# The first choice's row carries the residual, the final reads get a fixed order, and ScalarE's queue stores the output

### What is the reference?

```python
x = x + attention(layernorm(x))                       # linear attention, 16 heads; the sum is called x1
h = layernorm(x1).reshape(8192, 128)
weights = softmax(h @ W_router.T + b_router)          # 8 experts
topk = the two largest weights of a token, else 0
# an expert takes its first 1280 tokens in order; a later token is dropped there
y = relu(tokens_of_e @ experts_inter[e])              # 128 -> 512
out = (y @ experts_out[e]) * weight
x = x1 + sum of out over the experts that took the token
```

### What was edited?

- The payload row grows from 144 to 153 words: x1, weights, one-hot of the first choice (FIRST), one-hot of the second (SECOND), and one row number. `chosen` is written straight into it; `pair_id` goes.
- The first choice's row in `shares` carries x1: it is first stored there by a DMA for each sequence (for dropped tokens), and in the chunks ScalarE makes `own`, x1 times the one-hot, which VectorE adds as it weighs the row. Only the second rows are set to zero.
- At the end one addition of the two rows gives the output. Sequences are read in the order FINAL, with a computed `ends` for sequence 7 too; the fifth and later reads wait for `h_made` instead of `e_made`. ScalarE's queue issues the stores.
- GpSimd waits for the scatters of chunk c-2, not c-1, behind those of chunk c.

```diff
-    PAY = D + 2 * E
+    WEIGHT, FIRST, SECOND, NUMBER = D, D + E, D + 2 * E, D + 3 * E
+    PAY = NUMBER + 1
+    FINAL = (0, 1, 2, 7, 6, 5, 3, 4)
+    share_of = shares.rearrange("(b p t k) d -> b k p t d", b=NB, p=P, k=TOP)
...
@@ SyncE
             for b in range(NB):
-                sp.dma_start(shares_v[b], zeros[:]).then_inc(zeros_stored, ON_QUEUE)
-            for e in range(2, E):
-                load_w2(e)
+                sp.dma_start(share_of[b, 1], zeros[:]...).then_inc(zeros_stored, ON_QUEUE)
+            for b in range(NB):
+                sp.wait_ge(x1_ready, (b + 1) * CH)
+                sp.dma_start(share_of[b, 0], xs[:, b, :, 0:D]).then_inc(x1_stored, ON_QUEUE)
+                if b + 2 < E:
+                    load_w2(b + 2)
...
-            for b in range(NB):
-                if b < NB - 1:
-                    sp.wait_ge(stored, sp.value_load(ends[0:1, b:b + 1], min_val=1, max_val=CHUNKS))
-                else:
-                    sp.wait_ge(stored, CHUNKS)
-                if b == EARLY:
-                    sp.wait_ge(e_made, CHUNKS)
-                sp.dma_start(pair(b)..., shares_v[b]).then_inc(pair_in[b], ON_QUEUE)
-            for b in range(NB):
-                sp.wait_ge(out_ready, b + 1)
-                sp.dma_start(out_v[b], xs[:, b, :, 0:D]).then_inc(out_stored, ON_QUEUE)
+            for i, b in enumerate(FINAL):
+                sp.wait_ge(stored, sp.value_load(ends[0:1, b:b + 1], min_val=1, max_val=CHUNKS))
+                if i == EARLY:
+                    sp.wait_ge(h_made, 2 * CHUNKS)
+                sp.dma_start(pair(i)..., shares_v[b]).then_inc(pair_in[i], ON_QUEUE)
@@ GpSimd, behind the scatters of chunk c
-                if c > 0:
-                    settled(c - 1)
+                if c > 1:
+                    settled(c - 2)
+            settled(CHUNKS - 2)
             settled(CHUNKS - 1)
@@ TensorE, hidden(c)
                 if c == 1:
+                    pe.wait_ge(spots_ready, NB)
+                    mm(b_y[:, LAST0:LAST0 + E], ones_bf[:], seen[:, NB], start=True, stop=True).then_inc(counts_made, 1)
                     pe.wait_ge(needs_set, 1)
@@ ScalarE
+            def keep_own(c):
+                e, v = c % E, c % 2
+                act.wait_ge(rows_in[e], (c // E + 1) * ON_QUEUE)
+                wait(act, yo_ready, c - 1)
+                for k in range(PAIR):
+                    ins = f(own[:, v, k, :], rows[:, e, k, 0:D], ACT.Copy, scale=rows[:, e, k, FIRST + e:FIRST + e + 1])
+                ins.then_inc(own_ready, 1)
             def keep_yt(c):
                 v = c % 2
+                keep_own(c)
                 act.wait_ge(e_made, c + 1)
...
+            for i, b in enumerate(FINAL):
+                act.wait_ge(out_ready, i + 1)
+                nc.scalar.dma_start(out_v[b], xs[:, b, :, 0:D]).then_inc(out_stored, ON_QUEUE)
@@ VectorE, weigh_out(c)
-                v.tensor_copy(row_tokens[:, r], rows[:, e, :, D + E + e:D + E + e + 1]....bitcast(I32))
+                v.tensor_tensor(row_tokens[:, r], rows[:, e, :, NUMBER], rows[:, e, :, SECOND + e], ALU.add)
+                dve.wait_ge(own_ready, c + 1)
                 for k in range(PAIR):
-                    ins = v.tensor_scalar(yo[:, r, k, :], bank[6 + w][...],
-                                          rows[:, e, k, D + e:D + e + 1], None, ALU.mult)
+                    ins = v.scalar_tensor_tensor(out=yo[:, r, k, :], in0=bank[6 + w][...],
+                                                 scalar=rows[:, e, k, WEIGHT + e:WEIGHT + e + 1],
+                                                 in1=own[:, w, k, :], op0=ALU.mult, op1=ALU.add)
@@ VectorE, the end
-            for b in range(NB):
-                dve.wait_ge(pair_in[b], ON_QUEUE)
-                x1 = xs[:, b, :, 0:D]
-                v.tensor_tensor(x1, x1, pair(b)[:, :, 0, :], ALU.add).then_inc(pair_summed, 1)
-                dve.wait_ge(pair_summed, b + 1)
-                v.tensor_tensor(x1, x1, pair(b)[:, :, 1, :], ALU.add).then_inc(out_ready, 1)
+            for i, b in enumerate(FINAL):
+                dve.wait_ge(pair_in[i], ON_QUEUE)
+                v.tensor_tensor(xs[:, b, :, 0:D], pair(i)[:, :, 0, :], pair(i)[:, :, 1, :], ALU.add).then_inc(out_ready, 1)
```

More of the change, by code:

```diff
@@ L150, in moe_layer @@
         minus_one = sb("minus_one", [P, 1])
-        pair_id = sb("pair_id", [P, NB, TILES])
         xs = sb("xs", [P, NB, TILES, PAY])
-        stats = sb("stats", [P, AHEAD + NB, 2 * TILES, 6])
         ln = sb("ln", [P, 2, 10, 2 * TILES])
@@ L165, in moe_layer @@
         total = sb("total", [P, 3, TILES])
-        chosen = sb("chosen", [P, TOP, TILES, E])
         either = sb("either", [P, TILES, E])
@@ L179, in moe_layer @@
         needs = sb("needs", [P, NCH, E], I32)
-        ends = sb("ends", [P, NB - 1], I32)
+        ends = sb("ends", [P, NB], I32)
         rows = sb("rows", [P, E, PAIR, PAY])
@@ L195, in moe_layer @@
             pass
-        with nc.sbuf_tensor("short", [P, NCH, E, NB - 1], F32) as short, \
+        with nc.sbuf_tensor("short", [P, NCH, E, NB], F32) as short, \
                 nc.sbuf_tensor("late", [P, NCH, E], F32) as late, \
-                nc.sbuf_tensor("not_full", [P, NB - 1, E], F32) as not_full, \
-                nc.sbuf_tensor("last_chunk", [P, NB - 1, E], F32) as last_chunk, \
-                nc.sbuf_tensor("last_of", [P, NB - 1], F32) as last_of:
+                nc.sbuf_tensor("not_full", [P, NB, E], F32) as not_full, \
+                nc.sbuf_tensor("last_chunk", [P, NB, E], F32) as last_chunk, \
+                nc.sbuf_tensor("last_of", [P, NB], F32) as last_of:
             pass
@@ L206, in moe_layer @@
         with nc.sbuf_tensor("empty", [P, ET, PAY], F32) as empty, \
-                nc.sbuf_tensor("zeros", [P, TILES * TOP * D], F32) as zeros, \
+                nc.sbuf_tensor("zeros", [P, TILES * D], F32) as zeros, \
                 nc.sbuf_tensor("wr_raw", [E, P], F32) as wr_raw, \
@@ L210, in moe_layer @@
                 nc.sbuf_tensor("ones_f", [P, P], F32) as ones_f, \
+                nc.sbuf_tensor("stats", [P, AHEAD + NB, 2 * TILES, 6], F32) as stats, \
                 nc.sbuf_tensor("centre", [P, P], F32) as centre:
@@ L222, in moe_layer @@
         phiqt = sb("phiqt", [P, 2, CH, 512])
+        with nc.sbuf_tensor("own", [P, 2, PAIR, D], F32) as own:
+            pass
         on = sb("on", [P, CH, 512])
@@ L275, in moe_layer @@
         shared = [sem(f"shared{r}") for r in range(KEPT)]
-        zeros_set, zeros_stored = sem("zeros_set"), sem("zeros_stored")
+        own_ready = sem("own_ready")
+        zeros_set, zeros_stored, x1_stored = sem("zeros_set"), sem("zeros_stored"), sem("x1_stored")
         pair_in = [sem(f"pair_in{b}") for b in range(NB)]
-        pair_summed, out_ready, out_stored = sem("pair_summed"), sem("out_ready"), sem("out_stored")
+        out_ready, out_stored = sem("out_ready"), sem("out_stored")
         b_t0, b_t1, b_k, b_q, b_g, b_o0, b_o1, b_y = bank
@@ L289, in moe_layer @@
         POS0 = TILES * E
+        LAST0 = 480
         def run(eng, step, first, last, loop):
@@ L322, in walk, with pair, chosen @@
             last(CHUNKS - 1)
-        def pair(b):
-            return pair_early[:, b] if b < EARLY else pair_late[:, b - EARLY]
+        def pair(i):
+            return pair_early[:, i] if i < EARLY else pair_late[:, i - EARLY]
+        def chosen(n):
+            return xs[:, n, :, FIRST:NUMBER].rearrange("p t (k e) -> p k t e", k=TOP)
         def w1_bank(e):
@@ L364, in _ @@
             for b in range(NB):
-                sp.dma_start(shares_v[b], zeros[:]).then_inc(zeros_stored, ON_QUEUE)
-            for e in range(2, E):
-                load_w2(e)
+                sp.dma_start(share_of[b, 1], zeros[:].rearrange("p (t d) -> p t d", d=D)).then_inc(zeros_stored, ON_QUEUE)
+            for b in range(NB):
[3 more added lines that the diff above has]
+                    load_w2(b + 2)
             sp.wait_ge(needs_set, 1)
@@ L376, in _ @@
             sp.wait_ge(ends_set, 1)
-            for b in range(NB):
-                if b < NB - 1:
-                    sp.wait_ge(stored, sp.value_load(ends[0:1, b:b + 1], min_val=1, max_val=CHUNKS))
-                else:
-                    sp.wait_ge(stored, CHUNKS)
-                if b == EARLY:
-                    sp.wait_ge(e_made, CHUNKS)
-                sp.dma_start(pair(b).rearrange("p t k d -> p (t k d)"), shares_v[b]).then_inc(pair_in[b], ON_QUEUE)
-            for b in range(NB):
-                sp.wait_ge(out_ready, b + 1)
-                sp.dma_start(out_v[b], xs[:, b, :, 0:D]).then_inc(out_stored, ON_QUEUE)
+            for i, b in enumerate(FINAL):
+                sp.wait_ge(stored, sp.value_load(ends[0:1, b:b + 1], min_val=1, max_val=CHUNKS))
+                if i == EARLY:
+                    sp.wait_ge(h_made, 2 * CHUNKS)
+                sp.dma_start(pair(i).rearrange("p t k d -> p (t k d)"), shares_v[b]).then_inc(pair_in[i], ON_QUEUE)
```

(59 more changed lines are left out.)

### What did one profiled run look like?

The page is one execution under the profiler, slowest core; times in us unless marked ns, Lnnn a source line. Parts: engine busy times, 40 slices in busy tenths (PEclk is TensorE's granted clock), DMA queues, the critical chain, the costliest instruction groups (busy, mean ns, idle before and its releaser), DMA issues.

```text
span 367.7 us, 7244 instructions
## 1 busy us (share of the span) xinstructions
PE 297.8 (81%) x2258; PEld 258.7 (70%) x2258; DVE 274.0 (75%) x1040; ACT 163.3 (44%) x361; POOL 207.8 (57%) x228
## 2 busy tenths in 40 slices
PE   3968989898989898997579999999999999970000
PEld 2746667777777787764348999999999999960000
DVE  7758878888698989896787777777777777766570
ACT  1642364736383737433324555555565555520000
POOL 3000047457777777777777767677677675546000
PEclk9999999999999999999998999999999999995555
DMA  7789999412121211110041123233332335071999
GB/s 182 218 332 405 388 422 411 134 42 86 51 74 44 77 45 61 36 53 26 17 109 45 41 58 90 79 100 98 93 102 81 97 95 176 30 264 36 381 352 293
DMA packets 38629, 52.60 MB, mean 143 GB/s; under 512 B 5238, under 2 KB 31958, under 8 KB 36544
## 3 DMA queue, kind: packets, MB, share of 16 engines
q1 hardware_dynamic: 31936, 41.43, 33.3%
q0 software_dynamic: 6656, 10.72, 9.1%
HBM read 22.95 MB, written 33.16 MB: 153 GB/s over the span
## 4 chain that ended last, share of the span: by engine, by line
PE 68%; DVE 14%; DMA 7%; issue 3%; ACT 2%; POOL 1%; SPq 1%; POOLq 0%; DVEq 0%
PE bank L755 29%; PE bank L594 4%; PE bank L550 4%; PE bank L612 4%; DMA pair_late<-shares 3%; PE bank L557 3%; PE bank L575 3%; PE bank L542 3%; DVE top_idx L1116 2%; PE bank L763 2%; DMA shares<-yo,row_tokens 2%; PE bank L525 2%; PE bank L797 2%; PE bank L584 2%; PE bank L602 2%
## 5 line engine op out<-in xcount | busy, mean ns | idle before, releaser
L485 POOL DMA_INDIRECT places<-xs,spot x128 | 125.3, 979 | 89.9 <-issue 87.7
L505 POOL DMA_INDIRECT shares<-yo,row_tokens x80 | 79.3, 991 | 39.6 <-issue 16.9
L1330 DVE SCALAR_TENSOR_TENSOR hid_lo<-bank,hid_hi 128x512 fp32r<-128x512 f32 x80 | 55.3, 692 | 20.3 <-ACT hid_hi L965 19.2
L965 ACT ACTIVATE hid_hi<-bank 128x512 fp32r<-128x512 f32 x80 | 47.9, 598 | 19.6 <-PE bank L755 14.7
L755 PE MATMUL bank<-rt_hi,w_hi 128*128 128x256 f32 x160 | 48.8, 305 | 0.0
L755 PE MATMUL bank<-hid_hi,w_hi 128*128 128x256 f32 x160 | 48.5, 303 | 0.0
L755 PE MATMUL bank<-hid_lo,w_hi 128*128 128x256 f32 x160 | 45.2, 283 | 0.0
L755 PE MATMUL bank<-rt_lo,w_hi 128*128 128x256 f32 x160 | 45.2, 283 | 0.0
L755 PE MATMUL bank<-hid_hi,w_lo 128*128 128x256 f32 x160 | 45.2, 282 | 0.0
L755 PE MATMUL bank<-rt_hi,w_lo 128*128 128x256 f32 x160 | 45.2, 282 | 0.0
L972 ACT COPY yt<-bank 128x256 f32<-128x256 f32 x40 | 14.9, 373 | 42.9 <-PE bank L755 42.9
(11 more groups left out here) (157 smaller groups left out, 641.3 us busy)
## 6 DMA issues: line engine op xcount, KB each, us to landing
shares<-zeros SPq DMA_DIRECT2D x8, 1024.0 KB, 14.7
places<-empty SPq DMA_DIRECT2D x8, 720.0 KB, 9.3
rows<-places SPq DMA_DIRECT2D x40, 144.0 KB, 2.2
xs<-in_L_attn_x_dram SPq DMA_DIRECT2D x8, 512.0 KB, 4.9
pair_early<-shares SPq DMA_DIRECT2D x4, 1024.0 KB, 5.0
pair_late<-shares SPq DMA_DIRECT2D x4, 1024.0 KB, 8.7
out_dram<-xs SPq DMA_DIRECT2D x8, 512.0 KB, 6.1
w<-L_ffn_experts_inter_dram SPq DMA_DIRECT2D x8, 256.0 KB, 7.9
```

Source lines behind the costliest of these rows:

```text
L485: g.indirect_dma_start(out=places, out_offset=bass.IndirectOffsetOnAxis(ap=spot[:, b.n, k, t:t + 1], axis=0), in_=xs[:, b.n, t, :], in_off ...
L505: g.indirect_dma_start(out=shares, out_offset=bass.IndirectOffsetOnAxis(ap=row_tokens[:, c % KEPT, k:k + 1], axis=0), in_=yo[:, c % KEPT, ...
L965: f(hid_hl[0][:, v, 2 * h:2 * h + 2, :].rearrange("p i n -> p (i n)"), bank[2 + 2 * v + h][:], ACT.Relu).then_inc(h_hi_ready, 1)
L1330: v.scalar_tensor_tensor(out=lo, in0=bank[2 + 2 * w + h][:], scalar=0.0, in1=hi.bitcast(F32), op0=ALU.max, op1=ALU.subtract).then_inc(h_lo ...
```

### What were the times without the change?

| what | value |
|---|---|
| median of three runs | 370.07 us |
| span of the profiled execution (its own time was not recorded beside it) | 367.7 us |
| granted TensorE clock, mean | 0.943 |
| busy: PE / DVE / ACT / POOL | 297.8 / 274.0 / 163.3 / 207.8 us |
| chain that ended last | PE 68%, DVE 14%, DMA 7%, issue 3% |
| a read of a pair array, 1024 KB, issue to landing | 5.0 us (early), 8.7 us (late) |
| a store of 512 KB of the output, issue to landing | 6.1 us |

### Faster or slower?

The edit saved 1.4% of the run time.

| | kernel before | changed kernel |
|---|---|---|
| median of the runs of that comparison | 372.94 us (369.09 to 376.28, 4 runs) | 365.6 us (363.69 to 371.18, 4 runs) |
| ratio of the comparable runs | 1 | 0.9861, 95% interval 0.9816 to 0.9907 |
| span and mean granted clock of the profile read below | 367.7 us, 0.943 | 365.1 us, 0.942 |
| first expert product of TensorE, start | 195.4 us | 199.3 us |
| last `yo` of VectorE, end | 330.0 us | 336.0 us |

The change saves 1.4%, some 5 us of 370; 15 were forecast.

The account below looks back on a forecast made before the run. The prediction took the tail of the kernel before to be bound by DMA: 370 - 16 (tail) + 2 (expert stage) gives 356 us, and a perhaps quicker last store 355; range 349 to 365 us.

Parts of the forecast that it names:

- 16 us saved in the tail: Tail: bound by DMA before; with sequences 7, 6 and 5 read early, an end near 352, some 16 us less.
- 2 lost in the chunks: 40-chunk expert stage: 2 us allowed for ScalarE's copies, the longer payload row and the second count.
- a quicker last store: End of the tail: the last store may be a little quicker, taking the forecast from 356 to 355 us.
- Then behind 339.4 us stand two reads, one addition, and the last store with what is queued: an end near 352.: Tail: two reads (2.1 MB at 420 GB/s plus 1.6 us) to 346, addition 1.2, last store about 4.
- the 9.3 MB of the tail: Tail before, from 341 us: slice rates sum to about 9.3 MB, five reads of 1.05 MB and all eight stores.
- the sum: Tail: reads, addition and last store counted from the last scatter's landing at 339.35 us to an end near 352.
- its 2.23 us: Last scatter of expert rows in the kernel before: takes 2.23 us and lands at 339.35 us.
- sequences 7, 6 and 5 end before 3 and 4: Tail: late sequences probably end before chunk 39; if not, only three first stores move ahead, 1.6 MB or 4 us.
- ScalarE's two scaled copies fit into its idle time: Expert stage: two copies per chunk, about 0.41 us each; 0.8 mostly fits the 1.07 us wait before yt.
- The slower end that the forecast named: Expert stage: copies delay yt, hold TensorE 0.5 us per chunk, 20 us; tail gives 4: 386 us; slower 0.05.
- the longer row and the second count: Expert stage: longer payload row and second count, included in the 2 us allowed for the stage.

### Why was the prediction wrong?

The prediction was 355 us: 16 us saved in the tail (what follows the experts' last rows), 2 lost in the chunks, and perhaps 1 more saved by a quicker last store. The direction was right, and so was the place where the gain would arise; the size of the tail's gain was not. The cause of the measured outcome: the tail became 8.6 us shorter (from the end of the last expert row in `yo` to the end of the kernel, 37.7 before and 29.1 after), and 2.1 us of that are given back at the start of the chunks. That makes 6.5 us; measured were 1.4%, about 5. The difference is within the interval (0.9822 to 0.9914 of the time before, when the changed kernel was run again, is 3.2 to 6.6 us), and TensorE's clock points the same way, as the last point below says.

- **The step that failed: "Then behind 339.4 us stand two reads, one addition, and the last store with what is queued: an end near 352."** It let the early reads and stores run through the empty stretch of the DMA engines, the hole, without a price. They had three. First, room: the hole of the kernel before was some 12 us (329 to 341 us), or 4.4 MB at the 366 GB/s of the 25 us behind it, and of the 9.3 MB of the tail the sum left only what flows in the 11 us before 352, 4.0 MB, so that 5.3 MB had to pass in the hole: the reads of sequences 7, 6 and 5 and some four of the eight stores. Second, the reads of sequences 1 and 2, done before the hole in the kernel before, came into it as well: issued from 330.4 us, 5.0 us before VectorE starts the last expert row, against 321.1, 8.3 before it. That is one chunk later, which agrees with GpSimd's counting the scatters of chunk c-2 instead of c-1; this was read from the traces and not tried. Third, the last scatter of expert rows, on whose landing the last two reads wait: the sum took its 2.23 us over unchanged, and it took 7.4. Forecast and measurement, each counted from the end of the last expert row: scatter landed 9.3 and 12.2 us, the last two reads 6.7 and 9.6, the addition 1.2 and 1.3, the last stores 4.8 and 6.0; together 22.0 and 29.1.
- **The main cause is that the tail is now bound by the bytes of the DMA engines.** From 331.5 us to the end at 365.1 they are full: about 12.1 MB in 33.5 us, 360 GB/s (the rates of 330 to 335, 335 to 340 and 340 to 365 us are 243, 406 and 353 GB/s). With the four first stores of the output left out, 2.1 MB less, the tail was 4.5 us shorter although none of them stands in the chain of waits that ends last (the time, with a wide interval, was 2.4 us shorter). With all stores and all reads but the first held until the last scatter had landed, the tail was 39.0 us: 5.8 to the landing, 1.6 until data flows, and 31.6 for 11.5 MB, 364 GB/s.
- **The contention shows most in the last scatter**, 64 KB on whose landing the last two reads wait: 2.2 us with nearly empty engines, both in the kernel before and with reads and stores held back; 5.5 beside early stores alone (sequences read in the order 0 to 7); 5.0 and 6.2 beside early reads alone (four first stores left out, all stores behind the reads); 7.4 to 8.0 beside both, in three profiles. The 5.0 and 6.2 come from the same traffic, so about 1 us between two single profiles says nothing. The kernel before already showed this price: a scatter issued at 322 us, beside the reads of sequences 1 and 2, took 6.2 us. The Trainium skill, page "DMA: Bandwidth & Descriptors", section "Issuing engines are not separate DMA queues", says that transfers started by different engines run on the same 16 DMA engines and interleave, and that starting them from several engines saves only the time of issue. The trace agrees: with reads from SyncE's queue and stores from ScalarE's in flight the engines moved 353 GB/s from 340 us on, and 366 in the kernel before, where one queue issued both. So ScalarE's queue gave the stores an earlier start but no bandwidth of their own, and with them put back into SyncE's queue the kernel lost only 2.0 us of time.
- **That sequences 7, 6 and 5 end before 3 and 4 was right.** It was inferred from the bytes that GpSimd scattered, which say how many rows are missing and not to which sequence they belong, so it was a good guess rather than a reading. Sequence 7 was read with 1 and 2 from 330.4 us, and 6 and 5 from 340.4 us, before the last scatter had landed. With the sequences read in the order 0 to 7 the kernel took 0.9974 of the time before instead of 0.9868: the order carries 3.9 of the 5 us.
- **That ScalarE's two scaled copies fit into its idle time was right.** They kept it busy for 0.68 us a chunk, where 0.8 was allowed and 1.07 us of idle time were there, and the chunks kept their pace of 3.31 us. The 0.8 was the busy time of 60 similar copies over their count (24.7 us, 0.41 each), which overlap; one alone lasted 0.48. The slower end that the forecast named, the copies holding TensorE 0.5 us a chunk, did not come.
- **The 2 us allowed for the chunks were right in size, 2.1 us**, though in part by luck: the forecast named the longer row and the second count, and all of it came from the count: VectorE waits for the count that TensorE makes one chunk too late, and TensorE then waits for VectorE. With the count one chunk sooner the wait was 0.4 us and the way from the first expert product to the last expert row was 134.3 us, as before the change.
- **What the sum did not have**: the profile of the changed kernel begins its chunks 3.9 us later, at a lower granted clock. With the same code up to there another profile began them 0.7 us sooner than before the change, so this is the clock of a run and no term of the change that is shown. The other comparable runs hint that more of it is usual. A mean clock of 0.942 to 0.949 over 362 to 365 us, as the changed kernel's six comparable runs have it, means 37 to 42 us at the lower level of 0.50 (twice what the mean lacks to 1, times the span), some 25 of them in the tail; the kernel before, with 0.941 to 0.946 over 366 to 368 us in 11 of 15 such runs, has 40 to 43, some 36 of them in its longer tail. By this estimate 12 to 17 us of low clock stand ahead of the tail instead of 4 to 7. Ten more such microseconds went with a first expert product 3.9 us later in the profiles, so this would take some 2 to 4 us from the gain. Why it is so stays open.

### What carries over to other kernels?

An empty stretch of the DMA engines is worth its length times their rate, and no more: before work is moved there, add up all bytes from the first transfer to the end (here 12.1 MB at 360 GB/s, 33.5 us) and take the later of that and the chain. A small transfer on which everything waits gets slow when bulk transfers run beside it, so ask of each early read and store what gate it may delay, and look in the old trace for such a transfer beside bulk ones (here 6.2 us instead of 2.2); here filling the hole was still better than a quick gate with idle engines, by 9.4 us. When a new value is needed only late, see that finding it does not stand ahead of the first work of a stage.

### What did the runs show of the hardware?

- A scatter of 64 KB by GpSimd landed 2.2 us after its issue with the DMA engines nearly empty, and 5.0 to 8.0 us after it with reads or stores of 0.5 to 1 MB in flight. One such instruction of GpSimd near the end was shown with 1.9 to 2.0 us instead of 0.97; that is not the traffic alone, as the kernel before has it too (1.96 us at 334.85 us, with 39 GB/s on the DMA engines).
- Reads of 1 MB moved 408 to 434 GB/s with next to nothing beside them (325 to 328 us of the kernel before), and stores of the output, in rows of 512 bytes, 346 to 348 GB/s at its end.
- The same instructions up to the first expert product took 194.7, 199.3 and up to 202.0 us in different profiles, with some 7, 17 and 24 us of it at the lower granted clock (0.50, 1.2 GHz). In the changed kernel's profile the clock was low from about 186 to 196 us, where TensorE's waits of up to 2.0 us went before, and in the profile of the kernel before only for some 3 us between 192 and 196 us, behind a wait of 2.6 us. Five microseconds of that sort are as much as the whole change brings.
